# Output pass of a graph layer: loads and stores on two queues, and VectorE adding h in one tile of three

## The chip, the cores and the metric

The kernel runs on one core of one Trainium2 chip. The metric is device time in microseconds (us) of one execution; lower is better.

## The reference

There are 10000 nodes with 512 features and 5000 edges, sorted by destination, all float32. The reference computes

```
x1  = layernorm(x + message_sum(x, edge_attr))        # 64 paths of segment products, summed per node
agg = segment_sum(x1[src], dst);  h = where(indegree > 0, agg, x1)
h   = relu(h @ W.T + b)
h   = (h - mean(h)) * rsqrt(var(h) + eps) * gamma + beta     # over the nodes, per column
out = layernorm(x1 + h)                                # per row
```

The change touches the last two lines only. By then the column means and variances are known, and the batch norm is `h * factor + shift` with one factor and one shift per column.

## The kernel before

The nodes are cut into 79 tiles of 128 rows (the last has 16). Three passes run one after the other: messages and x1, the matrix product and the sums over edges, and the output pass, the only one that the change edits. When it begins, the unnormalized h of the nodes lies in SBUF in the arena (`zcols(n)` is the block of tile n), and x1 lies in HBM as `x1_d`. For each tile n the output pass does the following.

- GpSimd gathers the summed rows of those nodes that have edges from HBM into `zcols(n)` (L511, recorded at the helper's line L421). It issues 12 to 18 tiles ahead at first, and later when tile n - 6 has been scaled.
- SyncE loads x1 of the tile into one of six slots of `ring` (L353), and stores the finished tile from one of six buffers `out_rows` (L357).
- VectorE multiplies `zcols(n)` by the factor rows, which lie in the PSUM bank `p_misc` (L1094, semaphore `scaled`).
- TensorE sums three things in one of six PSUM banks `p_out`: x1 by a float32 identity (L640), the shift rows by a three-row bfloat16 product (L666), and the scaled h by a float32 identity again (L668, semaphore `res_ready`). Each float32 product shows as two matmul records.
- VectorE takes row statistics of that bank (L972, L976). ScalarE takes the root (L772), VectorE the reciprocal (L980) and the shift of the mean (L985), and ScalarE writes the normalized rows to `out_rows` (L820, semaphore `o_ready`).

The order on each engine is written out by hand. Each engine has a step for tile index j, and an instruction in the step may belong to a tile ahead. The VectorE step j is: multiply tile j+3, statistics of tile j+1, reciprocal and mean shift of tile j, aggregate of tile j+1. The ScalarE step j is: root of tile j+1, output of tile j. The TensorE step is one tile. The first tiles and the last are unrolled; those between run in a loop over groups of six, whose addresses come from registers. All engines are in order.

SyncE's step is what sets when x1 arrives. The load of tile j+4 (from tile 6 on it waits until tile j-2 has left its ring slot) stands ahead of a wait for the output of tile j and its store:

```
sp.wait_ge(S["res_ready"], n - X + 1)                                   # n = j + 4, X = 6
sp.dma_start(ring[0:rows, slot, :], drows(x1_d, n, rows))...            # L353
sp.wait_ge(S["o_ready"], n + 1)                                         # n = j
sp.dma_start(drows(out, n, rows), out_rows[slot][0:rows])...            # L357
```

So a load is also queued behind the output of the tile five before it.

Of the kernel before, what the change touches and what calls it, by code (L numbers as in the profile page):

```python
# [35 lines left out]
ALU = mybir.AluOpType  # L36
ACT = mybir.ActivationFunctionType
# [7 lines left out]
def build(nc, x, src, dst, edge_attr, coeffs, paths, W, b, gamma, beta, out):  # L45
# [27 lines left out]
    with es:  # L73
        def sb(name, shape, dt):
            return es.enter_context(nc.sbuf_tensor(name, shape, dt))

        def sem(name):
            return es.enter_context(nc.semaphore(name))
# [15 lines left out]
        def q_view(t, start, steps):  # L94
# [48 lines left out]
        ident = sb("ident", [P, P], F32)  # L143
# [9 lines left out]
        rstd = sb("rstd", [P, X], F32)  # L153
# [3 lines left out]
        out_rows = [xT[:, k, :, :].rearrange("p c q -> p (c q)") for k in range(2)] + [WT[:, 2, :], WT[:, 3, :],  # L157
                                                                                      acc[:, 0, :], acc[:, 1, :]]
# [6 lines left out]
        ones3 = WT[0:3, 1, P // 2:P].bitcast(BF16)  # L165
        shift3 = WT[0:3, 1, P:P + D // 2].bitcast(BF16)
# [27 lines left out]
        def p_edge(j, h):  # L194
# [3 lines left out]
        p_out = p_t + p_z + p_sum  # L198
# [12 lines left out]
            "square_total_out", "totals_turned", "var_ready", "diagonal_ready", "factor_rows", "parts_ready",  # L211
            "shift_rows", "shift_ready", "bn_loaded", "bn_root", "scaled", "res_ready", "nmr_ready", "o_ready",
            "carry0", "rank_step", "row_numbers", "rows_ready", "cols_psum", "same16_step", "same16_ready",
            "acc_zeroed", "negb_ready", "rows_v", "table_sent", "reloaded", "table_float", "away_ready", "table_clear",
        )}
        group_loaded = [sem(f"group_loaded{k}") for k in range(2)]
        x_loaded = [sem(f"x_loaded{k}") for k in range(X)]
# [9 lines left out]
        out_stored = [sem(f"out_stored{k}") for k in range(X)]  # L227


        def node_steps(eng, step, before, after, first=1):  # L230

            for n in range(-before, first * X):
                step(0, n)
            with eng.Fori(first, LAST_STEADY) as i:
                for s in range(X):
                    step(i, s)
            for n in range(LAST_STEADY * X, NT + after):
                step(0, n)

        def exists(i, j):  # L240
            return not isinstance(i, int) or 0 <= j < NT

        def tile(i, j):

            n = i * X + j
            rows = NREST if isinstance(i, int) and n == NFULL else P
            return n, j % X, i + j // X, rows

        def steady(i, n, least):

            return not isinstance(i, int) or n >= least

        def zcols(n):
            return zres[:, n * D:(n + 1) * D] if isinstance(n, int) else zres[:, bass.ds(n * D, D)]

        def col(t, n):
            return t[:, n:n + 1] if isinstance(n, int) else t[:, bass.ds(n, 1)]

        def drows(t, n, rows):
            return t[n * P:n * P + rows, :] if isinstance(n, int) else t[bass.ds(n * P, rows), :]  # L260
# [15 lines left out]
        def _(sp):  # L276
# [69 lines left out]
            sp.wait_ge(S["acc_ready"], NT + ET)  # L346

            def out_io(i, j):
                if exists(i, j + 4):
                    n, slot, use, rows = tile(i, j + 4)  # L350
                    if steady(i, n, X):
                        sp.wait_ge(S["res_ready"], n - X + 1)
                    sp.dma_start(ring[0:rows, slot, :], drows(x1_d, n, rows)).then_inc(x1_back[slot], 16)  # L353
                if exists(i, j):
                    n, slot, use, rows = tile(i, j)
                    sp.wait_ge(S["o_ready"], n + 1)
                    sp.dma_start(drows(out, n, rows), out_rows[slot][0:rows]).then_inc(out_stored[slot], 16)  # L357

            node_steps(sp, out_io, 4, 2)
            for slot in range(X):  # L360
                sp.wait_ge(out_stored[slot], 16 * len(range(slot, NT, X)))

# [153 lines left out]
        def _(pe):  # L516
# [120 lines left out]
            def take_x1(i, j):  # L637
                n, slot, use, rows = tile(i, j)
                pe.wait_ge(x1_back[slot], 16 * use + 16)
                pe.matmul(p_out[slot][0:rows, :], ident[0:rows, 0:rows], ring[0:rows, slot, :], start=True, stop=False)  # L640
# [18 lines left out]
            def residual(i, j):  # L659
                if exists(i, j):  # L660
                    n, slot, use, rows = tile(i, j)
                    if steady(i, n, X):
                        pe.wait_ge(S["o_ready"], n - X + 1)
                    if steady(i, n, 4):
                        take_x1(i, j)
                    pe.matmul(p_out[slot][0:rows, :], ones3[:, 0:rows], shift3, start=False, stop=False)  # L666
                    pe.wait_ge(S["scaled"], n + 1)
                    pe.matmul(p_out[slot][0:rows, :], ident[0:rows, 0:rows], zcols(n)[0:rows], start=False,  # L668
                              stop=True).then_inc(S["res_ready"], 1)

            node_steps(pe, residual, 0, 0)


        @block.scalar
        def _(act):
# [94 lines left out]
            def standard_deviation(n, slot, use, rows, done):  # L770
                act.wait_ge(S["mv_ready"], done + n + 1)
                act.activation(col(stdv, slot)[0:rows], col(mv, 2 * slot + 1)[0:rows], ACT.Sqrt,  # L772
                               bias=epsc[0:rows]).then_inc(S["std_ready"], 1)
# [38 lines left out]
            def out_acts(i, j):  # L812
                if exists(i, j + 1):
                    standard_deviation(*tile(i, j + 1), NT)
                if exists(i, j):
                    n, slot, use, rows = tile(i, j)
                    act.wait_ge(S["nmr_ready"], NT + n + 1)
                    if steady(i, n, X):
                        act.wait_ge(out_stored[slot], 16 * use)
                    act.activation(out_rows[slot][0:rows], p_out[slot][0:rows, :], ACT.Identity, scale=col(rstd, slot)[0:rows],  # L820
                                   bias=col(nmr, slot)[0:rows]).then_inc(S["o_ready"], 1)

            node_steps(act, out_acts, 1, 0)


        @block.vector
        def _(dve):
# [143 lines left out]
            def row_stats(slot, rows, rin):  # L971
                dve.bn_stats(stat6[0:rows, slot % 2, :], rin).then_inc(S["stats6"], 1)  # L972

            def mean_variance(slot, rows):

                dve.bn_aggr(mv[0:rows, 2 * slot:2 * slot + 2], stat6[0:rows, slot % 2, :]).then_inc(S["mv_ready"], 1)  # L976

            def reciprocal(n, slot, rows, done):
                dve.wait_ge(S["std_ready"], done + n + 1)
                dve.reciprocal(col(rstd, slot)[0:rows], col(stdv, slot)[0:rows]).then_inc(S["rstd_ready"], 1)  # L980

            def shift_of_mean(n, slot, rows, done):

                dve.wait_ge(S["rstd_ready"], done + n + 1)
                dve.scalar_tensor_tensor(col(nmr, slot)[0:rows], col(mv, 2 * slot)[0:rows], -1.0, col(rstd, slot)[0:rows],  # L985
                                         ALU.mult, ALU.mult).then_inc(S["nmr_ready"], 1)
# [84 lines left out]
            for c in range(KD):  # L1071
                last = dve.tensor_scalar(diagonal[:, c, :], ident[:], factor[:, c:c + 1], None, ALU.mult)
# [10 lines left out]


            def out_vec(i, j):
                if exists(i, j + 3):
                    n, slot, use, rows = tile(i, j + 3)
                    if not steady(i, n, X):
                        dve.wait_ge(h_patched[slot], 16)
                    elif not steady(i, n, 2 * X):  # L1090
                        dve.wait_ge(h_patched_early[slot], 16)
                    else:
                        dve.wait_ge(h_patched[slot], 16 * use)
                    dve.tensor_tensor(zcols(n)[0:rows], zcols(n)[0:rows], p_misc[0:rows, :], ALU.mult).then_inc(S["scaled"], 1)  # L1094
                if exists(i, j + 1):
                    n, slot, use, rows = tile(i, j + 1)
                    dve.wait_ge(S["res_ready"], n + 1)
                    row_stats(slot, rows, p_out[slot][0:rows, :])
                if exists(i, j):
                    n, slot, use, rows = tile(i, j)  # L1100
                    reciprocal(n, slot, rows, NT)
                if exists(i, j + 1):
                    dve.wait_ge(S["stats6"], NT + tile(i, j + 1)[0] + 1)
                if exists(i, j):
                    n, slot, use, rows = tile(i, j)
                    shift_of_mean(n, slot, rows, NT)
                if exists(i, j + 1):
                    n, slot, use, rows = tile(i, j + 1)
                    mean_variance(slot, rows)

            node_steps(dve, out_vec, 3, 0, first=2)


# [21 lines left out]
```

## Time and profile before

| | us |
|---|---|
| median of 3 runs | 916.79 |
| lowest and highest | 915.17 and 925.83 |
| the profiled execution, its own time | 916.84 |
| its span from first to last instruction | 915.0 |
| TensorE busy in the span | 631.2 (69%) |
| VectorE busy | 731.7 (80%) |
| ScalarE busy | 429.0 (47%) |
| GpSimd busy | 383.4 (42%) |

The span leaves out 1.84 us that the profiled execution's time has around it. Busy shares over the whole span mix three passes with different limits; the output pass fills the time from about 726 us to the end, so it must be read by windows of that stretch. DVE is VectorE, PE is TensorE, PEld its weight loads, ACT is ScalarE, POOL is GpSimd, SP or SPq is SyncE and its queue. `x_d` in a row is `x1_d`; `xT`, `WT` and `acc` written by L820 are the six output buffers; `p_t`, `p_z` and `p_sum`, two banks each, are `p_out`.

### The profile page before, as it was taken

To read this page: it belongs to the slowest core of one execution; us is meant where nothing else is said; L and a number is where in the kernel's file an instruction comes from. 1 tells how busy PE (TensorE), PEld (TensorE's weight loads), DVE (VectorE), ACT (ScalarE), POOL (GpSimd) and SP (SyncE) were. 2 spreads that over 40 slices of the span, in tenths; PEclk is the share of its full clock that TensorE was granted. 3 is DMA by queue.
4 is the path that set the end of the run, shared out by engine and by line. 5 is a ranking of instruction groups with operands and counts; after the bars stand their busy time and mean duration, and the time that the engine had idled before them with its cause. 6 is when DMAs were issued, how large, how long until landed. Compare 5 with 4: busy or idle time off the path is not lost.

```text
span 915.0 us, 14947 instructions
## 1 busy us (share of the span) xinstructions
PE 631.2 (69%) x2292; PEld 394.3 (43%) x2292; DVE 731.7 (80%) x1842; ACT 429.0 (47%) x976; POOL 383.4 (42%) x384
## 2 busy tenths in 40 slices
PE   0003203504526448899999898996999999999997
PEld 0002102303325336677777677773555423233332
DVE  3578999999977448999999889996777557677775
ACT  3002302321616246677667666774777234344444
POOL 4763856677563022223222222221555524444440
PEclk9999657966859679999999999998999989999999
DMA  6742706707417347667767766764889568888885
GB/s 237 210 119 84 215 1 192 246 23 212 135 49 236 132 154 234 228 240 245 243 238 245 235 221 232 245 216 160 253 270 284 169 218 262 267 275 279 275 278 189
DMA packets 96176, 188.69 MB, mean 206 GB/s; under 512 B 18026, under 2 KB 18232, under 8 KB 95742
## 3 DMA queue, kind: packets, MB, share of 16 engines
q1 hardware_dynamic: 69470, 130.01, 41.4%
q0 software_dynamic: 26656, 58.21, 22.0%
q14 instruction: 43, 0.35, 0.2%
q8 instruction: 7, 0.11, 0.1%
HBM read 129.16 MB, written 83.78 MB: 233 GB/s over the span
## 4 chain that ended last, share of the span: by engine, by line
PE 24%; DMA 20%; issue 20%; DVE 15%; DVEq 12%; ACT 5%; SPq 1%; POOL 1%; ACTq 1%; POOLq 0%
DVEq L939 8%; DMA ring<-sum,node_row 7%; DMA ring<-in_x 5%; DVE arena L939 5%; DMA ring<-z_d,cols_i 4%; DVEq L947 4%; DVE stat L972 3%; PE p_sum L668 3%; DVE acc L1030 3%; DVE arena L947 3%; DMA ring<-x_d 3%; PE p_sum L640 2%; PE p_t L668 2%; PE p_z L668 2%; ACT sq L776 2%
## 5 line engine op out<-in xcount | busy, mean ns | idle before, releaser
L939 DVE SCALAR_TENSOR_TENSOR arena<-arena 128x320 f32 (+1 forms) x320 | 153.8, 481 | 36.7 <-issue 14.2
L421 POOL DMA_INDIRECT ring<-sum,node_row x79 | 83.4, 1056 | 219.9 <-DMA ring<-in_x 197.2
L772 ACT ACTIVATE stdv<-mv,epsc 128x1 f32<-128x1 f32 (+1 forms) x158 | 46.5, 294 | 193.1 <-DVE mv L976 193.0
L947 DVE TENSOR_TENSOR arena<-arena 128x320 f32 (+1 forms) x320 | 133.6, 417 | 3.5 <-DVE arena L947 1.8
L588 PE MATMUL p_z<-W_hi,x_hi 128*128 128x512 f32 (+1 forms) x316 | 124.2, 393 | 0.0
L589 PE MATMUL p_z<-W_lo,x_hi 128*128 128x512 f32 (+1 forms) x316 | 124.2, 393 | 0.0
L421 POOL DMA_INDIRECT arena<-sum,node_row x79 | 78.7, 997 | 107.7 <-DVE arena L1094 88.3
L585 PE MATMUL p_z<-W_hi,x_lo 128*128 128x512 f32 (+1 forms) x316 | 92.8, 416 | 24.2 <-DVE x_lo L995 20.6
L547 PE MATMUL p_z<-ring,ident 128*128 128x256 f32 x80 | 25.4, 446 | 107.6 <-DMA ring<-in_x,cols_i 105.6
L547 PE MATMUL p_t<-ring,ident 128*128 128x256 f32 x80 | 27.4, 475 | 71.8 <-DMA ring<-in_x,cols_i 69.5
L585 PEld LDWEIGHTS p_z<-W_hi,x_lo 128*128 128x128 f32 (+1 forms) x316 | 53.4, 188 | 46.9 <-issue 39.5
L972 DVE BATCH_NORM_STATS2 stat<-ring 128x6 f32<-128x512 f32 (+1 forms) x79 | 54.3, 688 | 17.3 <-DMA ring<-sum,node_row 17.1
L547 PEld LDWEIGHTS p_z<-ring,ident 128*128 128x128 f32 x80 | 16.7, 221 | 114.0 <-issue 106.1
L588 PEld LDWEIGHTS p_z<-W_hi,x_hi 128*128 128x128 f32 (+1 forms) x316 | 59.5, 188 | 14.0
L589 PEld LDWEIGHTS p_z<-W_lo,x_hi 128*128 128x128 f32 (+1 forms) x316 | 59.4, 188 | 13.7
L755 ACT ACTIVATE ring<-ring,nmr,rstd 128x512 f32<-128x512 f32 (+1 forms) x79 | 64.9, 822 | 0.4 <-DVE nmr L985 0.4
L421 POOL DMA_INDIRECT ring<-z_d,cols_i x40 | 41.6, 1040 | 50.4 <-PE p_t L537 16.9
L421 POOL DMA_INDIRECT arena<-in_x,cols_i x40 | 40.1, 1002 | 50.7 <-DVEq L958 28.6
L1017 DVE TENSOR_TENSOR acc<-acc,sq 128x512 f32<-128x512 f32 (+1 forms) x79 | 54.6, 692 | 6.4 <-ACT sq L776 2.9
L1030 DVE SCALAR_TENSOR_TENSOR acc<-arena,noedge,acc 128x512 f32<-128x512 f32 (+1 forms) x79 | 58.8, 745 | 0.0
L776 ACT ACTIVATE sq<-arena,noedge 128x512 f32 (+2 forms) x79 | 57.2, 725 | 1.4 <-DVE arena L1006 1.4
L421 POOL DMA_INDIRECT ring<-in_x,cols_i x40 | 39.9, 998 | 41.4 <-PE p_z L537 26.3
(171 smaller groups left out, 1386.3 us busy)
## 6 DMA issues: line engine op xcount, KB each, us to landing
ring<-in_x SPq DMA_DIRECT2D x78, 256.0 KB, 2.7
x_d<-ring SPq DMA_DIRECT2D x78, 256.0 KB, 2.6
z_d<-arena SPq DMA_DIRECT2D x78, 256.0 KB, 2.0
ring<-x_d SPq DMA_DIRECT2D x78, 256.0 KB, 2.9
sum<-ring SPq DMA_DIRECT2D x60, 256.0 KB, 3.7
out<-xT SPq DMA_DIRECT2D x26, 256.0 KB, 2.7
out<-WT SPq DMA_DIRECT2D x26, 256.0 KB, 2.6
out<-acc SPq DMA_DIRECT2D x26, 256.0 KB, 2.6
```

Source lines behind the costliest of these rows:

```text
L421: pool.indirect_dma_start(dest, None, table, bass.IndirectOffsetOnAxis(index[0:rows, at:at + 1], 0), **bounds).then_inc(done, 16)
L547: pe.matmul(p_edge(j, h), ident0[:], ring[:, j % 4, halves[h]], start=True, stop=False)
L585: mm = pe.matmul(p_z[k][0:rows, :], x1_lo[:, c, 0:rows], W_hi[:, c, :], start=(c == 0), stop=False)
L588: pe.matmul(p_z[k][0:rows, :], x1_hi[:, k, c, 0:rows], W_hi[:, c, :], start=False, stop=False)
L589: mm = pe.matmul(p_z[k][0:rows, :], x1_hi[:, k, c, 0:rows], W_lo[:, c, :], start=False, stop=(c == KD - 1))
L668: pe.matmul(p_out[slot][0:rows, :], ident[0:rows, 0:rows], zcols(n)[0:rows], start=False, stop=True).then_inc(S["res_ready"], 1)
L755: act.activation(ring[0:rows, slot, :], ring[0:rows, slot, :], ACT.Identity, scale=col(rstd, slot)[0:rows], bias=col(nmr, slot)[0:rows]).t ...
L776: act.activation(sq[0:rows, par, :], rows_in, ACT.Square, scale=mask).then_inc(S["sq_ready"], 1)
L939: dve.scalar_tensor_tensor(prod[n % 4].rearrange("p (t s) -> p t s", s=EXT)[:, 0:size, :], part(x_src[k], src, size), coef[:, n:n + 1], pa ...
L947: dve.tensor_tensor(to, to, prod[n % 4].rearrange("p (t s) -> p t s", s=EXT)[:, 0:size, :], ALU.add).then_inc(S["path_step"], 1)
L972: dve.bn_stats(stat6[0:rows, slot % 2, :], rin).then_inc(S["stats6"], 1)
L1030: dve.scalar_tensor_tensor(acc[0:rows, 0, :], rows_in, mask, acc[0:rows, 0, :], ALU.mult, ALU.add).then_inc(S["acc_ready"], 1)
```

## The change

`by_vector(j)` is true for every third tile (j = 2, 5, 8 and so on). For these tiles TensorE leaves out the product L668; its sum of x1 and shift is ready after L666. VectorE adds that sum from PSUM to the scaled h in the arena, takes the statistics there, and ScalarE reads the arena in place of the bank. SyncE now only loads x1, with no offset, and waits only for the ring slot. The stores are issued by ScalarE: in its step j, after the root of tile j+1, it waits for its own output of tile j-1 and issues that tile's store.

```diff
+        def by_vector(j):
+            return j % 3 == 2
...
             def out_io(i, j):
-                if exists(i, j + 4):
-                    n, slot, use, rows = tile(i, j + 4)
+                if exists(i, j):
+                    n, slot, use, rows = tile(i, j)
                     if steady(i, n, X):
                         sp.wait_ge(S["res_ready"], n - X + 1)
                     sp.dma_start(ring[0:rows, slot, :], drows(x1_d, n, rows)).then_inc(x1_back[slot], 16)
-                if exists(i, j):
-                    n, slot, use, rows = tile(i, j)
-                    sp.wait_ge(S["o_ready"], n + 1)
-                    sp.dma_start(drows(out, n, rows), out_rows[slot][0:rows]).then_inc(out_stored[slot], 16)
-            node_steps(sp, out_io, 4, 2)
+            node_steps(sp, out_io, 0, 0)
...
-                    pe.matmul(p_out[slot][0:rows, :], ones3[:, 0:rows], shift3, start=False, stop=False)
-                    pe.wait_ge(S["scaled"], n + 1)
-                    pe.matmul(p_out[slot][0:rows, :], ident[0:rows, 0:rows], zcols(n)[0:rows], start=False,
-                              stop=True).then_inc(S["res_ready"], 1)
+                    last = pe.matmul(p_out[slot][0:rows, :], ones3[:, 0:rows], shift3, start=False, stop=by_vector(j))
+                    if not by_vector(j):
+                        pe.wait_ge(S["scaled"], n + 1)
+                        last = pe.matmul(p_out[slot][0:rows, :], ident[0:rows, 0:rows], zcols(n)[0:rows], start=False,
+                                         stop=True)
+                    last.then_inc(S["res_ready"], 1)
...
             def out_acts(i, j):
                 if exists(i, j + 1):
                     standard_deviation(*tile(i, j + 1), NT)
+                if exists(i, j - 1):
+                    n, slot, use, rows = tile(i, j - 1)
+                    act.wait_ge(S["o_ready"], n + 1)
+                    act.dma_start(drows(out, n, rows), out_rows[slot][0:rows]).then_inc(out_stored[slot], 16)
                 if exists(i, j):
...
-                    act.activation(out_rows[slot][0:rows], p_out[slot][0:rows, :], ACT.Identity, scale=col(rstd, slot)[0:rows],
+                    rows_in = zcols(n) if by_vector(j) else p_out[slot]
+                    act.activation(out_rows[slot][0:rows], rows_in[0:rows, :], ACT.Identity, scale=col(rstd, slot)[0:rows],
...
             def out_vec(i, j):
+                if by_vector(j + 1) and exists(i, j + 1):
+                    n, slot, use, rows = tile(i, j + 1)
+                    dve.wait_ge(S["summed"], 2 * use + slot // 3 + 1)
                 if exists(i, j + 3):
...
                     dve.tensor_tensor(zcols(n)[0:rows], zcols(n)[0:rows], p_misc[0:rows, :], ALU.mult).then_inc(S["scaled"], 1)
+                if by_vector(j + 2) and exists(i, j + 2):
+                    n, slot, use, rows = tile(i, j + 2)
+                    dve.wait_ge(S["scaled"], n + 1)
+                    dve.wait_ge(S["res_ready"], n + 1)
+                    dve.tensor_tensor(zcols(n)[0:rows], zcols(n)[0:rows], p_out[slot][0:rows, :], ALU.add
+                                      ).then_inc(S["summed"], 1)
                 if exists(i, j + 1):
                     n, slot, use, rows = tile(i, j + 1)
-                    dve.wait_ge(S["res_ready"], n + 1)
-                    row_stats(slot, rows, p_out[slot][0:rows, :])
+                    if by_vector(j + 1):
+                        row_stats(slot, rows, zcols(n)[0:rows])
+                    else:
+                        dve.wait_ge(S["res_ready"], n + 1)
+                        row_stats(slot, rows, p_out[slot][0:rows, :])
```

## Rows read from the trace of the kernel before

**Rows 1.** Windows of the output pass: each engine's busy us (count), clock, DMA share, GB/s.

```profile
735.00:755.00 20.00, 17.84 (x34) 5.57 (x32) 10.61 (x33) 6.83 (x14) 4.39 (x6) 0.83 0.67 224
...
875.00:895.00 20.00, 19.72 (x44) 6.60 (x44) 14.17 (x44) 8.70 (x18) 8.32 (x9) 1.00 0.88 280
```

**Rows 2.** TensorE in the loop, from 815 us: start, us, what it ran.

```profile
815.13 1.02 PE L640 MATMUL p_t<-ring,ident 128*128 128x512 f32 x2
816.08 0.38 PE L666 MATMUL p_t<-WT 3*128 3x512 bf16 x1
816.39 1.13 PE L668 MATMUL p_t<-arena,ident 128*128 x2
817.36 1.02 PE L640 MATMUL p_z<-ring,ident 128*128 128x512 f32 x2
```

**Rows 3.** Groups of instructions, 740 to 910 us: busy, mean ns; idle before.

```profile
L421 POOL DMA_INDIRECT arena<-sum,node_row x62 | 61.8, 996 | 92.7 <-DVE arena L1094 87.7 <-issue 5.1
L1094 DVE TENSOR_TENSOR arena<-arena,p_misc 128x512 f32 x60 | 41.3, 688 | 3.1 <-issue 2.8
...
L972 DVE BATCH_NORM_STATS2 stat<-p_sum 128x6 f32<-128x512 f32 x25 | 17.5, 699 | 19.0 <-PE p_sum L668 19.0
```

**Rows 4.** TensorE and SyncE's queue, 728 to 743 us.

```profile
728.05 1.12 PE L668 MATMUL p_t<-arena,ident 128*128 128x512 f32 x2
...
733.13 1.02 PE L640 MATMUL p_sum<-ring,ident 128*128 128x512 f32 x2
...
733.22 0.43 SPq L353 DMA_DIRECT2D ring<-x_d  x1
...
737.68 2.08 PE L640 MATMUL p_sum<-ring,ident 128*128 128x512 f32 x2 [2.16 <-DMA ring<-x_d]
...
742.09 1.91 PE L640 MATMUL p_t<-ring,ident 128*128 128x512 f32 x2
```

**Rows 5.** SyncE's queue and TensorE, 757 to 762 us.

```profile
757.10 0.35 SPq L357 DMA_DIRECT2D out<-WT  x1
...
757.69 0.34 SPq L353 DMA_DIRECT2D ring<-x_d  x1
...
761.83 0.67 PE L640 MATMUL p_z<-ring,ident 128*128 128x512 f32 x1 [0.71 <-DMA ring<-x_d]
```

**Rows 6.** VectorE while it doesn't wait, 733 to 735 us.

```profile
733.32 0.65 DVE L1094 TENSOR_TENSOR arena<-arena,p_misc 128x512 f32<-128x512 f32 x1
733.89 0.69 DVE L972 BATCH_NORM_STATS2 stat<-p_z 128x6 f32<-128x512 f32 x1
...
734.92 0.66 DVE L1094 TENSOR_TENSOR arena<-arena,p_misc 128x512 f32<-128x512 f32 x1
```

**Rows 7.** VectorE at a turn of its loop, 871 us.

```profile
870.97 0.69 DVE L1094 TENSOR_TENSOR arena<-arena,p_misc 128x512 f32 x1 [0.31 <-issue]
```

**Rows 8.** Windows of 6 us, columns as in rows 1.

```profile
736.00:742.00 6.00, 4.32 (x5) 1.39 (x6) 1.15 (x5) 0.96 (x2) 3.42 (x4) 0.62 0.96 328
778.00:784.00 6.00, 5.27 (x13) 1.54 (x11) 3.82 (x12) 1.92 (x4) 2.99 (x3) 1.00 0.94 302
```

**Rows 9.** DMA queues, 740 to 910 us: packets, MB, share of 16 engines.

```profile
q1 hardware_dynamic: 20688, 37.64, 68.8%
q0 software_dynamic: 5059, 6.53, 11.2%
```

**Rows 10.** ScalarE in the loop, from 816 us.

```profile
816.48 0.29 ACT L772 ACTIVATE stdv<-mv,epsc 128x1 f32<-128x1 f32 x1 [1.37 <-DVE mv L976]
816.68 0.76 ACT L820 ACTIVATE acc<-p_sum,nmr,rstd 128x512 f32<-128x512 f32 x1
```

**Rows 11.** SyncE's loads of x1: issue ns min/median/max, first and last start.

```profile
L353 SPq DMA_DIRECT2D ring<-x_d x79: 337/338/724, 716.5 to 904.1; - x79
```

**Rows 12.** Its stores: us from issue to landing.

```profile
DMA to landing us min/median/max: 1.6/2.7/6.3
```

**Rows 13.** TensorE's last tile, 908 us.

```profile
908.13 1.03 PE L640 MATMUL p_t<-ring,ident 16*16 16x512 f32 x2
```

More of the change, by code:

```diff
@@ L213, in build @@
             "carry0", "rank_step", "row_numbers", "rows_ready", "cols_psum", "same16_step", "same16_ready",
-            "acc_zeroed", "negb_ready", "rows_v", "table_sent", "reloaded", "table_float", "away_ready", "table_clear",
+            "acc_zeroed", "negb_ready", "rows_v", "table_sent", "reloaded", "table_float", "away_ready", "table_clear", "summed",
         )}
@@ L819, in out_acts @@
                         act.wait_ge(out_stored[slot], 16 * use)
-                    act.activation(out_rows[slot][0:rows], p_out[slot][0:rows, :], ACT.Identity, scale=col(rstd, slot)[0:rows],
+                    rows_in = zcols(n) if by_vector(j) else p_out[slot]
+                    act.activation(out_rows[slot][0:rows], rows_in[0:rows, :], ACT.Identity, scale=col(rstd, slot)[0:rows],
                                    bias=col(nmr, slot)[0:rows]).then_inc(S["o_ready"], 1)
-            node_steps(act, out_acts, 1, 0)
+            node_steps(act, out_acts, 1, 1)
         @block.vector
```

## The prediction

> **What bounds the kernel now.** I read the windows of the output pass first, then one period of TensorE, then what breaks that period, and last how much room the other engines and the DMA engines have.
>
> The reader is to see in the windows that from 875 to 895 us TensorE is busy 19.72 of 20 us, VectorE 14.17, ScalarE 8.70 and GpSimd 8.32, with the DMA engines 0.88 busy at 280 GB/s [rows 1]. TensorE's own timeline gives the period: 0.95 us from the x1 product to the shift product, 0.31 from there to the h product, 0.97 from there to the next tile, 2.23 in all [rows 2]. VectorE's statistics wait for that h product (19.0 us over 25 tiles of one pair of banks), and GpSimd's gathers wait for VectorE's multiply, which is only pacing [rows 3]. So TensorE sets the pass, with two exceptions.
>
> The first is the start. Tile 4's x1 product runs at 733.13, tile 5's only at 737.68, after 2.16 us idle, because its load went out at 733.22, behind tile 0's output [rows 4]. After this idle time TensorE runs at its lower level: the product of 1.02 us takes 2.08, which is 1.2 in place of 2.4 GHz, and the granted clock is 0.83 over the window from 735 [rows 1, 4]. The second is small stalls of the same kind: the load at 757.69 stands behind the store of 757.10, and tile 14's product waits 0.71 us for it until 761.83, 4.1 us after the issue [rows 5]. Tile 6 starts at 742.09 and tile 78 at 908.13 [rows 4, 13]: 72 periods in 166.04 us, where 72 x 2.23 would be 160.56. The stalls, with the slow first periods, are the other 5.5.
>
> **The change part by part.** The sum is made as: when tile 6 starts, 72 periods, the tail.
>
> *TensorE.* One tile in three loses the step of 0.97 us: 1.26 in place of 2.23. Three tiles take 2 x 2.23 + 1.26 = 5.72, so TensorE alone would go at 1.91 per tile.
>
> *VectorE.* While it waited for nothing, a step took 1.60 us, from the multiply at 733.32 to the next at 734.92 [rows 6]. In the loop the multiply takes 0.69 in place of 0.65, there is an idle 0.31 at a turn of six tiles [rows 6, 7], and address work of a few hundredths; I take 1.70. The add is an operation that this pass doesn't have. The nearest row is the multiply, two arrays of 128x512 with one in PSUM: 0.57 from its start to the next start [rows 6] at the least, 0.69 in full [rows 3] at the most; it can't be below nothing, as VectorE is in order. I take 0.69, a third per tile: 1.70 + 0.23 = 1.93. Ends: 1.60 + 0.19 = 1.79 and 1.93 + 0.1. The statistics of these tiles read SBUF in place of PSUM, which I cost at nothing.
>
> The add also brings a wait: in step j it wants tile j+2's sum of x1 and shift, where before only tile j+1's was wanted. Behind it stand the statistics of tile j+1, the reciprocal of tile j and so its output, and the next multiply that TensorE waits for. Its cost lies between 0 and one TensorE tile, 2.23 us in three tiles. I take 0: that sum needs no multiply, only x1 and the bank, TensorE may run up to the multiply of tile j+3, and at 1.91 it is the faster of the two. At the start, tile 2's sum comes about 1 us after VectorE wants it; tile 6's multiply, before at 734.92 [rows 6], then comes near 736.5, and TensorE needs it near 737.9.
>
> *ScalarE.* From root to output it takes 0.20, the output 0.76 [rows 10]. An issue from ScalarE is not in the trace. The nearest row is SyncE's: 0.34 usually, 0.72 at the longest [rows 11]; as the upper bound I take a wait until the store has landed, 2.7 [rows 12]; nothing below zero, since the instruction is added. With 0.35 its step is 0.20 + 0.35 + 0.76 = 1.31, under 1.93, so it is hidden under VectorE. Behind the issue stand the output of tile j and the root of tile j+2; the reciprocal that needs this root comes only after the next multiply and statistics. The wait for its own output of tile j-1 is over when the root of tile j+1 can begin. Stores go out about one step later than now; their buffer is wanted six tiles, some 12 us, later, and they land in at most 6.3 [rows 12].
>
> *SyncE.* The load of tile n now waits only for the ring slot, that is tile n-6's sum; TensorE wants it five tiles later, 9.6 us at 1.93. The late load of rows 5 took 4.1. So these stalls go unless landing times double. At the start six loads go out at once, and tile 6's follows tile 0's sum, ready at about 729.2 [rows 4]. Tile 5 then follows tile 4 directly, and tile 6 starts at 733.13 + 2.23 + 1.26 = 736.6 in place of 742.09, with no idle stretch ahead of a slow clock.
>
> *What is late next: the DMA engines.* A tile moves 0.524 MB of x1 and output (two of 128x512 words), and 6.53 MB of gathered rows over 62 gathers [rows 3, 9] make 0.105: 0.629 MB. At 1.93 us that is 326 GB/s. From 740 to 910 us 44.17 MB kept them busy for 68.8 + 11.2 = 80% [rows 9], so a full share would be 325 GB/s, or 1.94 us per tile. A mixed stretch has reached 328 at a share of 0.96, another 302 at 0.94 [rows 8].
>
> The Trainium skill, "DMA: Bandwidth & Descriptors", section "Issuing engines are not separate DMA queues", speaks against the part on the queues: all issuers share the 16 DMA engines, and several issuers save only issue time. In this trace that time is 0.34 per transfer, already hidden; what is late is a load behind a wait, and the rule doesn't exclude that moving the wait helps. By the rule alone the late loads would stay (a rival below).
>
> *The sum.* TensorE 1.91, VectorE 1.93 and the DMA engines 1.94 come within 0.03 of each other, so they can't all run full. The ends are 1.91 (nothing lost) and 0.629 MB at 302 GB/s, 2.08. I take 2.00, the middle. 736.6 + 72 x 2.00 = 880.6. The tail from tile 78's start to the end is 915.0 - 908.13 = 6.9 [rows 13]; the last tile is no vector tile and its last store only changes its issuer, so it stays: 887.5. With the 1.8 us of the profiled execution around its span: **889.3 us**. That execution took 916.84, and the median of the runs is 916.79, so nothing is to be shifted. Of the 27.5 us, 5.5 come from the start and 22 from the periods (166.0 to 144).
>
> **The rivals.**
>
> *DMA bound.* Queues fill and the rate stays between the 280 GB/s of now and the 302 of one good stretch: 2.25 to 2.08 us per tile, 907 to 895, 902 in the middle. For it: three bounds lie together and the share is 0.88 already. Against: 328 GB/s in a mixed stretch, and 280 is what TensorE asks for now.
>
> *The queues bring nothing.* Loads stay late: tile 6 starts at 742.09 - 0.97 = 741.1, and a period is 1.93 + 5.5/72 = 2.01: 741.1 + 144.7 + 6.9 + 1.8 = 894.5. Against: rows 4 and 5 show the load behind the store. This is the rule of the skill taken alone.
>
> *TensorE's floor.* VectorE's step is near its lower end, and the period is 1.91: 736.6 + 137.5 + 8.7 = 882.8. For it: steps of 1.60 in rows 6.
>
> *Slower: ScalarE blocked by its stores.* If an issue holds the in-order ScalarE until the store has landed, its step is 0.96 + 2.7 = 3.66 and the time 736.6 + 263.5 + 8.7 = 1009. It decides from a period of 1.93, an issue of 0.97; it is slower than now from an issue of 1.42. Against: the longest of 79 loads held SyncE 0.72.
>
> **How the numbers follow.** Chances: the forecast, periods of 1.94 to 2.07 (885 to 894), 0.52; DMA bound 0.20, a third of that under the line of 2%; queues bring nothing 0.08; TensorE's floor 0.13; blocked ScalarE 0.04; something small that keeps it within 2%, 0.03. A measurement of this kernel tells about 2% from no change; the line is 898.4. Faster: 0.52 + 0.08 + 0.13 + 0.07 = 0.80. Same: 0.13 + 0.03 = 0.16. Slower: 0.04. The range runs from 881, the floor less 1 to 2 us for start and tail, to 903, past the middle of the DMA case.
>
> **What would show it.** Right: tile 5's product directly behind tile 4's, with clock 1.00 in the window from 735; no wait of TensorE for x1; L668 with two thirds of its count; VectorE near 1.9 busy of 2.0, and the gap ahead of its statistics nearly gone; a DMA share of 0.95 or more; an issue of 0.35 on ScalarE. Wrong: a long wait ahead of the add, TensorE idle for the DMA of x1 again, a clock under 1 in the loop, or ScalarE's queue held by its stores.

## The result, and the profile after

The changed kernel took 890.11 us (median of four runs, 887.79 to 896.2) where the kernel before took 915.98 beside it: a ratio of 0.972, interval 0.967 to 0.977. The forecast was 889.3, so it is faster by about the amount that was forecast. The terms behind it were not all right, though: in the profiled execution the pass starts 1.3 us later and its tail is 2.5 us longer than forecast, and of the three bounds behind the forecast period two were too low and one too high.

The profiled execution took 892.42 us with a span of 890.8, which leaves 1.6 around it. The next three views answer to the windows, to the start and to the loop of before [rows 1, 2, 4, 5].

Windows of the output pass of the changed kernel; columns are the time, PE, PEld, DVE, ACT and POOL busy us with counts, the granted clock, the DMA share, GB/s:

```profile
735.00:755.00 20.00, 19.63 (x45) 6.48 (x44) 18.66 (x60) 11.92 (x23) 7.42 (x8) 1.00 0.92 308
...
775.00:795.00 20.00, 19.39 (x45) 6.17 (x43) 17.64 (x54) 10.31 (x20) 9.73 (x10) 1.00 0.95 323
...
815.00:835.00 20.00, 19.41 (x44) 6.35 (x44) 17.87 (x55) 10.76 (x21) 9.93 (x10) 1.00 0.97 314
...
855.00:875.00 20.00, 19.64 (x44) 6.45 (x44) 18.03 (x55) 10.88 (x21) 8.87 (x9) 1.00 0.96 310
```

TensorE is no longer the only full engine: VectorE went from 14.2 of 20 us to 17.6 to 18.7, ScalarE from 8.7 to 10.3 to 11.9, the DMA engines from 0.88 at 280 GB/s to 0.92 to 0.97 at 308 to 323 in these windows. The clock is 1.00 from 735 on, where it was 0.83.

TensorE's timeline at the start, tiles 0 (its h product), 4, 5 and 6 (their x1 products):

```profile
730.07 1.13 PE L669 MATMUL p_t<-arena,ident 128*128 128x512 f32 x2
...
734.00 1.02 PE L640 MATMUL p_sum<-ring,ident 128*128 128x512 f32 x2
...
735.71 1.12 PE L669 MATMUL p_sum<-arena,ident 128*128 128x512 f32 x2 [0.37 <-DVE arena L1104]
736.67 1.02 PE L640 MATMUL p_sum<-ring,ident 128*128 128x512 f32 x2
...
737.94 1.12 PE L640 MATMUL p_t<-ring,ident 128*128 128x512 f32 x2
```

Tile 5 now follows tile 4 without a wait for x1 (2.67 after it, as tile 4's h product at 735.71 waits 0.37 for the multiply), and tile 6 starts 7.9 us after tile 0's h product; before, it was 14.0 [rows 4]. The forecast had 8.6. That tile 0 comes 2.0 us later than before has two other sources: 1.0 of it is there before the pass begins (the column sums of the accumulator start at 717.58 in place of 716.56), and the other 1.0 is a stretch of TensorE at half clock, told at the end.

TensorE and VectorE around a vector tile in the loop; bracketed is the idle time ahead and what ended it:

```profile
799.50 1.02 PE L640 MATMUL p_t<-ring,ident 128*128 128x512 f32 x2
...
799.90 0.69 DVE L1104 TENSOR_TENSOR arena<-arena,p_misc 128x512 f32 x1
...
801.65 0.69 DVE L1104 TENSOR_TENSOR arena<-arena,p_misc 128x512 f32 x1
801.73 1.02 PE L640 MATMUL p_z<-ring,ident 128*128 128x512 f32 x2
...
803.00 1.12 PE L640 MATMUL p_z<-ring,ident 128*128 128x512 f32 x2
...
803.79 0.69 DVE L1104 TENSOR_TENSOR arena<-arena,p_misc 128x512 f32 x1 [0.35 <-issue]
...
804.40 0.68 DVE L1109 TENSOR_TENSOR arena<-arena,p_z 128x512 f32 x1
...
804.64 1.12 PE L669 MATMUL p_z<-arena,ident 128*128 x2 [0.20 <-DVE arena L1104]
...
805.59 1.02 PE L640 MATMUL p_sum<-ring,ident 128*128 128x512 f32 x2
...
806.20 0.69 DVE L1104 TENSOR_TENSOR arena<-arena,p_misc 128x512 f32 x1
```

The four x1 products stand 2.23, 1.27 and 2.59 apart: the vector tile (801.73) is the short one. VectorE's multiplies stand 1.75, 2.14 and 2.41 apart, with an idle 0.35 at the turn of the loop, and TensorE's next h product waits 0.20 for the multiply. So VectorE sets the pace here. Over six tiles its multiplies advance by 12.09 us, 2.015 per tile, and from tile 6 to tile 78 (737.94 to 881.37) the mean period is 143.43 / 72 = 1.992: the first 21 tiles still run at TensorE's own 1.945, while the lead of VectorE's multiplies lasts.

When SyncE's loads land (us after the issue), what they wait for (us in all, times, longest), and what a store costs ScalarE (issue ns min/median/max):

```profile
DMA to landing us min/median/max: 2.5/4.8/6.9
```

```profile
SPq L357 <- PE p_t L669: 38.1, 23, 2.1
...
SPq L357 <- PE p_z L666: 6.7, 11, 0.8
```

```profile
L820 ACTq DMA_DIRECT2D out<-acc x26: 338/338/359, 743.7 to 887.4; - x26
```

Loads take 4.8 us to land in place of 2.9, and yet no instruction of TensorE waits for x1 in the loop any more. They wait only for the ring slot (the sum of six tiles before). A store holds ScalarE 0.34 us, as it held SyncE.

TensorE's last tile, VectorE's last add and the statistics of tiles 76 and 77, and the last output and store:

```profile
881.37 1.03 PE L640 MATMUL p_t<-ring,ident 16*16 16x512 f32 x2
...
881.88 0.67 DVE L1109 TENSOR_TENSOR arena<-arena,p_sum 128x512 f32<-128x512 f32 x1
...
882.47 0.68 DVE L979 BATCH_NORM_STATS2 stat<-p_sum 128x6 f32<-128x512 f32 x1
...
883.49 0.66 DVE L979 BATCH_NORM_STATS2 stat<-arena 128x6 f32<-128x512 f32 x1
...
887.84 0.77 ACT L827 ACTIVATE xT<-p_t,nmr,rstd 16x512 f32<-16x512 f32 x1 [0.47 <-ACT acc L827]
888.64 0.35 ACTq L820 DMA_DIRECT2D out<-xT  x1
```

From there to the end it is 9.4 us, where it was 6.9 [rows 13].

### The profile page after: what moved, and what is told of

The parts are those of the page before. It is cut to its first block, busy times and chain, and to the rows that moved or that the text cites. A ratio compares the mean times of both kernels' runs of the same rounds, so it can differ in the third digit from the quotient of the medians.

```text
span 890.8 us, 15008 instructions
## 1 busy us (share of the span) xinstructions
PE 607.0 (68%) x2240; PEld 386.9 (43%) x2240; DVE 744.5 (84%) x1868; ACT 438.1 (49%) x976; POOL 383.2 (43%) x384
## 4 chain that ended last, share of the span: by engine, by line
DVE 26%; issue 22%; DMA 18%; DVEq 13%; PE 13%; ACT 5%; SPq 1%; POOL 1%; ACTq 0%; POOLq 0%
DVEq L946 8%; DVE stat L979 8%; DMA ring<-sum,node_row 8%; DMA ring<-in_x 7%; DVE arena L946 5%; DVEq L954 4%; PE p_tab L607 3%; DVE arena L954 3%; DVE acc L1037 3%; DVE arena L1104 2%; PE p_t L537 2%; PE p_z L537 2%; DMA ring<-z_d,cols_i 2%; DVE arena L1109 2%; ACT sq L778 2%
## 5 line engine op out<-in xcount | busy, mean ns | idle before, releaser
L1104 DVE TENSOR_TENSOR arena<-arena,p_misc 128x512 f32 (+2 forms) x79 | 53.3, 677 | 6.3 <-issue 3.3
```

## The experiments

The kernel before had a median of 916.0, 923.2, 916.2 and 919.4 us on the chips that were used, so times are compared by their ratio to the kernel before on the same chip, and the pass itself by its own trace: the period (x1 product of tile 6 to that of tile 78, by 72) and the tail (from there to the end of the span). Two profiles each of the change and of one_queue_order agree to 0.1 us in 72 periods and in the tail; the two of half_unrolled differ by 1.2 us in the periods (1.938 and 1.921).

| kernel | period us | tail us | ratio to before |
|---|---|---|---|
| before | 2.306 | 6.9 | 1 |
| the change | 1.992 | 9.4 | 0.972 (0.967 to 0.977) |
| queues_alone | 2.232 | 8.0 | 0.984 (0.981 to 0.987) |
| vector_alone | 2.951 | 8.3 | 1.045 (1.042 to 1.048) |
| lead_five | 2.227 | 7.6 | 0.993 (0.989 to 0.997) |
| one_queue_order | 1.992 | 7.9 | 0.966 (0.964 to 0.968) |
| vector_unrolled | 1.945 | 9.1 | 0.962 (0.960 to 0.964) |
| order_unrolled | 1.945 | 7.6 | 0.968 (0.962 to 0.973) |
| half_unrolled | 1.938 | 8.8 | 0.966 (0.961 to 0.971) |
| half_no_gathers | 1.900 | 9.1 | one run |
| half_no_multiply | 1.802 | 7.6 | one run |

**The queues alone (queues_alone).**

```diff
         def by_vector(j):
-            return j % 3 == 2
+            return False
```

> Only the part on the queues: SyncE loads, ScalarE stores, and no vector tiles. Theory (what was late was a load queued behind a wait): tile 5 follows tile 4 at once, no wait for x1, TensorE at 2.23 us per tile; tile 6 at 737.6, 72 x 2.23 = 160.6, tail and frame 8.7: 907 us. Rival (issuers share the DMA engines, so another issuer brings nothing): 916 us with the stalls still there.

The period is 2.232, TensorE's own grid of 2.23 without a stall, and the time 910.73 against 923.19, a gain of 12 where 9 were expected. The ratio is 0.984. A window of it, columns as above:

```profile
745.00:765.00 20.00, 20.00 (x46) 6.88 (x45) 14.37 (x46) 9.56 (x19) 5.74 (x6) 1.00 0.88 276
```

TensorE is busy for all 20 us. So the part on the queues does what its theory said: it takes out the stalls, and no more can be had from it, since TensorE is then full.

**The vector tiles alone (vector_alone).** SyncE's step and ScalarE's are put back as they were before the change; the rest stays. Against the changed kernel:

```diff
-                if exists(i, j):
-                    n, slot, use, rows = tile(i, j)
+                if exists(i, j + 4):
+                    n, slot, use, rows = tile(i, j + 4)
...
+                if exists(i, j):
+                    n, slot, use, rows = tile(i, j)
+                    sp.wait_ge(S["o_ready"], n + 1)
+                    sp.dma_start(drows(out, n, rows), out_rows[slot][0:rows]).then_inc(out_stored[slot], 16)
...
-                    act.wait_ge(S["o_ready"], n + 1)
-                    act.dma_start(drows(out, n, rows), out_rows[slot][0:rows]).then_inc(out_stored[slot], 16)
```

> Only the part on the engines: one tile in three is added by VectorE, and SyncE's loads and stores stay as before the change. Theory (the two parts need each other): a load goes out only behind the output five tiles before it, so five tiles can't take less than landing 4.1 us, TensorE's tile 2.2, and statistics to output 4.5, in all 10.8 to 11.5 us, or 2.2 to 2.3 per tile: 908 to 916 us, with waits for x1 at most tiles. Rival (the parts add up): 2.0 per tile with the start stall kept, 895 to 898 us.

Both missed: 966.28 us, slower than before by 4.5%, with a period of 2.951. The windows, and one ring of the wait:

```profile
755.00:775.00 20.00, 15.92 (x27) 4.42 (x28) 10.80 (x33) 6.24 (x13) 3.98 (x4) 0.83 0.55 179
...
835.00:855.00 20.00, 16.76 (x29) 5.13 (x29) 12.46 (x37) 6.99 (x15) 6.99 (x7) 0.76 0.64 202
```

```profile
824.60 0.69 DVE L1109 TENSOR_TENSOR arena<-arena,p_z 128x512 f32 x1 [2.20 <-PE p_z L670]
...
826.60 0.78 ACT L827 ACTIVATE xT<-p_t,nmr,rstd 128x512 f32<-128x512 f32 x1
...
827.55 0.35 SPq L361 DMA_DIRECT2D out<-xT  x1
...
828.10 0.34 SPq L357 DMA_DIRECT2D ring<-x_d  x1
...
830.89 1.10 PE L644 MATMUL p_sum<-ring,ident 128*128 128x512 f32 x2 [1.46 <-ACT WT L827]
...
832.41 0.69 DVE L1109 TENSOR_TENSOR arena<-arena,p_sum 128x512 f32 x1 [1.92 <-PE p_sum L670]
```

The add of a vector tile (824.60) had waited 2.20 us for that tile's sum. Behind it in VectorE's order stand the statistics and the reciprocal that the output of the tile two before needs (826.60). Its store goes at 827.55, and only then the load of the tile three after the first (828.10), which lands 2.7 us later, just before that tile's x1 product starts (830.89). (The row's bracket names ScalarE's output of 830.08, but the count that TensorE needs there was reached with earlier outputs; the load is what comes last.) Its sum frees the next add at 832.41. That is a ring of three tiles in 7.81 us, here at full clock: 2.00 from the add to the output, 1.50 to the load's issue, 2.79 to that x1 product, 1.52 to the next add. In the mean it takes 3 x 2.951 = 8.85, with the clock at 0.76 to 0.91 in most windows. My expectation counted five tiles to a ring, because it left the add's wait out.

**One tile more of lead (lead_five).** The ring theory was tested by one change in vector_alone, the lead of the loads.

```diff
-                if exists(i, j + 4):
-                    n, slot, use, rows = tile(i, j + 4)
+                if exists(i, j + 5):
+                    n, slot, use, rows = tile(i, j + 5)
...
-            node_steps(sp, out_io, 4, 2)
+            node_steps(sp, out_io, 5, 2)
```

> The kernel with vector tiles alone, whose SyncE step loads tile j+5 in place of j+4 ahead of the store of tile j; nothing else. Theory (with a load four tiles ahead, load, add, output two tiles back, store and the next load close a ring of three tiles that takes 7.8 us or more; one tile more makes it a ring of four): 7.8 / 4 = 1.95 to 8.85 / 4 = 2.21 us per tile against 2.95, 140 to 159 us for 72 tiles, 0.97 to 0.99 of the kernel before. Rival (the stores on SyncE's queue or the add itself are the cost, not the lead): 2.6 per tile or more, slower than the kernel before.

The period fell to 2.227, just above the upper end, and far under the rival's 2.6. The ratio of 0.993 is a little above the 0.97 to 0.99 expected; a stall at the start was left, 3.19 us of TensorE's idle time ahead of tile 6's x1 product. One round of its loop:

```profile
807.99 0.69 DVE L1109 TENSOR_TENSOR arena<-arena,p_z 128x512 f32 x1
...
809.99 0.78 ACT L827 ACTIVATE xT<-p_t,nmr,rstd 128x512 f32<-128x512 f32 x1
...
811.50 0.36 SPq L357 DMA_DIRECT2D ring<-x_d  x1
...
815.39 1.13 PE L644 MATMUL p_t<-ring,ident 128*128 128x512 f32 x2 [0.66 <-DMA ring<-x_d]
...
821.52 0.69 DVE L1109 TENSOR_TENSOR arena<-arena,p_z 128x512 f32 x1 [0.31 <-PE p_z L670]
```

The ring is still there, but it is not quite the ring of four that I expected, though 4 x 2.227 = 8.91 lies near the 8.85 of the ring of three. The load behind the add's output is now that of the tile four ahead, which is no vector tile; it took 3.89 us from its issue to the x1 product, and the next vector tile stands two tiles behind it. So the round shown closes after six tiles and 13.53 us, 2.26 per tile. VectorE's adds wait 16 us in all from 755 to 905 us, where they waited 51 from 755 to 955 in vector_alone. So the add's wait is a cost, and the lead of the loads is what shortens it.

**Order or issuer (one_queue_order).** The change, but ScalarE issues nothing, and SyncE does both:

```diff
-                if exists(i, j):
-                    n, slot, use, rows = tile(i, j)
+                if exists(i, j + 6):
+                    n, slot, use, rows = tile(i, j + 6)
...
+                if exists(i, j - 2):
+                    n, slot, use, rows = tile(i, j - 2)
+                    sp.wait_ge(S["o_ready"], n + 1)
+                    sp.dma_start(drows(out, n, rows), out_rows[slot][0:rows]).then_inc(out_stored[slot], 16)
```

> The changed kernel with both loads and stores on SyncE, in another order: in its step j it loads tile j+6 (once tile j has left the slot) and then stores tile j-2, whose output is done by then; ScalarE issues nothing. Theory (the order matters, not the issuer): 890 us like the changed kernel, within 3. Rival (the second queue itself matters): loads late again, 900 us or more.

The period is the same 1.992, and the tail is 1.5 us shorter (7.9), since ScalarE's last outputs don't take turns with issues. So the second queue is not needed: what matters is that a load no longer stands behind a wait that is not yet over. By the section "Issuing engines are not separate DMA queues" of the Trainium skill's page "DMA: Bandwidth & Descriptors", another issuer saves issue time only; the trace agrees, with 0.34 us per store moved from one engine to the other and no change of the period.

**VectorE written out (vector_unrolled).**

```diff
-            node_steps(dve, out_vec, 3, 0, first=2)
+            for n in range(-3, NT):
+                out_vec(0, n)
```

> The changed kernel with VectorE's output pass written out in place of its loop of six tiles, so that addresses are fixed; same instructions otherwise. Theory (VectorE's step is the bound at 12.09 us for six tiles, 0.4 of it the turn of the loop): its steps become 1.60, 1.60 and 2.20, TensorE is next at 1.945 per tile, 72 x 0.05 to 0.07 = 4 to 5 us: 885 to 886. Rival (the DMA engines are the bound): 890, unchanged.

The period fell to 1.945, and the ratio is 0.962. VectorE around an add, and a window:

```profile
818.97 0.66 DVE L1104 TENSOR_TENSOR arena<-arena,p_misc 128x512 f32<-128x512 f32 x1
...
820.64 0.65 DVE L1104 TENSOR_TENSOR arena<-arena,p_misc 128x512 f32<-128x512 f32 x1
...
822.31 0.65 DVE L1104 TENSOR_TENSOR arena<-arena,p_misc 128x512 f32<-128x512 f32 x1
823.17 0.69 DVE L1109 TENSOR_TENSOR arena<-arena,p_z 128x512 f32<-128x512 f32 x1 [0.22 <-PE p_z L666]
...
824.80 0.66 DVE L1104 TENSOR_TENSOR arena<-arena,p_misc 128x512 f32<-128x512 f32 x1
```

```profile
780.00:800.00 20.00, 20.00 (x45) 6.75 (x46) 18.09 (x55) 11.21 (x22) 10.55 (x11) 1.00 0.97 326
```

Now the add waits 0.22 for TensorE's sum (L666), and TensorE is busy 20.00 of 20: the bound has gone from VectorE to TensorE. That the DMA engines went on to 326 GB/s by this alone speaks against them as the bound of the changed kernel.

**Both, and every second tile (order_unrolled, half_unrolled, half_no_gathers, half_no_multiply).** order_unrolled joins the last two edits; half_unrolled adds to it the lines below; the last two leave work out of half_unrolled, and each ran once: half_no_gathers leaves out the gathers and VectorE's waits for them, half_no_multiply VectorE's multiply of h by the factor.

```diff
-            return j % 3 == 2
+            return j % 2 == 1
...
-                    dve.wait_ge(S["summed"], 2 * use + slot // 3 + 1)
+                    dve.wait_ge(S["summed"], 3 * use + slot // 2 + 1)
```

> The kernel with loads and stores on SyncE in the new order (load tile j+6, store tile j-2) and VectorE's output pass written out without a loop. Theory (the two add up): TensorE's period of 1.945 and the shorter tail of about 7.9 us: 1.5 to 2 us faster than the kernel written out with ScalarE's stores, ratio to before about 0.960. Rival (with one queue the loads are late at the faster pace): 2.0 per tile, ratio 0.966.

> As the kernel with the new order and VectorE written out, but every second tile is added by VectorE in place of every third. Theory (TensorE 3.60 for two tiles, 1.80; VectorE 2 x 1.60 + 0.60 = 3.80 for two, 1.90): VectorE binds at 1.90, 72 x 0.045 = 3 us faster than with every third. Rival (the DMA engines bind at 1.94): no faster than with every third, with waits for x1 or for the gathered rows.

> As the kernel with every second tile, but the gathers of summed rows into h and the waits for them are left out, so nodes with edges keep their rows without the messages; 0.105 of 0.629 MB per tile less to move. Theory (VectorE binds): still 1.90 per tile. Rival (the DMA engines bind): if the kernel with every second tile stands at 1.94 or above, this one falls to VectorE's 1.90 or below.

> As the kernel with every second tile on VectorE, but the multiply of h by the factor is left out, so h isn't scaled; VectorE has 0.57 us less per tile, 1.33, and TensorE's need is 1.80. DMA theory (a full share of 325 GB/s is 1.94 us per tile): the period stays at 1.9 or above, with waits for x1, the gathered rows or the stores. Rival (the DMA engines have room left): TensorE's 1.80, at a rate near 349 GB/s.

order_unrolled kept both gains in its trace, 1.945 and a tail of 7.6; its ratio, 0.968, lies nearer the 0.966 of the rival than the 0.960 of the theory, and its interval doesn't tell them apart. half_unrolled's period is 1.938, not 1.90, and without the gathers it is 1.900. That looks like the DMA engines, but the rows say otherwise; VectorE's mean shift (the shift of the mean), 780 to 860 us, of half_unrolled and then of half_no_gathers (busy us, mean ns of one, idle before):

```profile
L992 DVE SCALAR_TENSOR_TENSOR nmr<-mv,rstd 128x1 f32<-128x1 f32 x41 | 7.8, 189 | 4.3
```

```profile
L985 DVE SCALAR_TENSOR_TENSOR nmr<-mv,rstd 128x1 f32<-128x1 f32 x42 | 6.7, 160 | 4.7 <-DVE rstd L980 0.5
```

No instruction of VectorE waits for a transfer in either; with the gathers the mean shift takes 189 ns in place of 160 in the mean and holds what follows. In most of half_unrolled's loop VectorE's shorter step, the one without an add, takes 1.67 us in place of 1.60, which comes to 0.035 per tile there, near the 0.038 between the two periods. And half_no_multiply, where VectorE has room, runs at TensorE's 1.80:

```profile
750.00:770.00 20.00, 20.00 (x46) 6.34 (x44) 13.91 (x50) 11.48 (x23) 11.44 (x12) 1.00 1.00 346
770.00:790.00 20.00, 20.00 (x45) 6.55 (x45) 14.63 (x53) 10.72 (x22) 10.63 (x12) 1.00 1.01 354
```

TensorE is full, and the DMA engines move 346 to 354 GB/s at a share of 1.00 to 1.01. So 1.94 per tile was no bound of theirs.

**The three versions side by side (changed_again, order_again, half_again), on one chip.** They are the changed kernel, one_queue_order and half_unrolled.

> The changed kernel once more, so that it stands beside the two next ones on one chip: ratio to before about 0.971.

> Loads and stores on SyncE in the new order, vector tiles as in the change. Theory (the order matters, not the issuer; ScalarE's issues only lengthen the tail, 9.4 against 7.9 us): 1 to 2 us faster than the changed kernel. Rival (no difference): within 0.5 us.

> New order, VectorE written out, every second tile added by VectorE. Theory (72 x (1.992 - 1.938) = 4 us from the period, about 1 from the tail): 4 to 5 us faster than the changed kernel. Rival (no difference): within 1 us.

The ratios are 0.9685 (0.9659 to 0.9712), 0.9709 (0.9679 to 0.9740) and 0.9684 (0.9648 to 0.9720). The traces repeat the first ones (1.992 with a tail of 9.5, 1.992 with 7.9, 1.921 with 8.8), so from tile 6 on half_again is 143.39 + 9.46 - 138.32 - 8.79 = 5.7 us shorter than the changed kernel, but the medians are 891.58, 891.51 and 889.78, and the runs of one kernel spread over 8 to 11 us. So order_again's expected 1 to 2 us and half_again's 4 to 5 us did not come out: the medians differ from the changed kernel's by 0.1 and 1.8 us. In the two profiles of the changed kernel the spread is not from the loop: they differ by 5.4 us in span (890.8 and 896.2), their tile 6 by the same 5.4 (737.94 and 743.35), and the column sums ahead of the pass already by 3.8 (717.58 and 721.36). Neither of the two is shown to be faster than the changed kernel as a whole. vector_unrolled's ratio lies lowest, 0.962, but it was not run beside the changed kernel, and order_unrolled, in its trace 1.5 us shorter than vector_unrolled from tile 6 on, has 0.968 on another chip.

## Why the prediction came out as it did

| term | forecast | the profiled execution |
|---|---|---|
| tile 6 starts | 736.6 | 737.9 |
| 72 periods | 144.0 | 143.4 |
| tail | 6.9 | 9.4 |
| around the span | 1.8 | 1.6 |
| sum | 889.3 | 892.4 |

The median of 890.11 is 0.8 us from the forecast, the profiled execution 3.1, and the four runs spread over 8.4, so that it came as close as 0.8 is luck.

*What bounds the kernel before* was right: the queues alone give a pass of pure 2.23 periods.

*The start* was right in mechanism and within 0.7 us once counted from tile 0, but two things in it were left out of the sum. Tile 2 is a vector tile too, so tile 4's x1 product comes 3.93 us after tile 0's h product in place of 5.08; and tile 4 then takes 2.67 in place of 2.23, since its h product waits for the multiply. That the sum's 736.6 is 1.3 early is due to tile 0, which comes 2.0 later.

*TensorE's floor* of 1.91 was too low by 0.04: the x1 product behind a shift product starts 1.27 after the last in place of 1.26, and its own step to the next shift product is 1.05 in place of 0.95 (803.00 to 804.05 in the trace). So three tiles take 2.23 + 1.27 + 2.33 = 5.83 in place of 5.72. vector_unrolled and order_unrolled show the floor, 1.945.

*VectorE's step* was mis-sized: 1.93 was forecast, 2.015 measured. I took 1.60 + 0.10 + 0.23, with the turn of the loop inside the 0.10. But the plain step in the loop is 1.70 without the turn, and the turn's 0.44 per six tiles (I had read 0.31) comes on top; the add is 0.70 as forecast, and one step in six is 1.75. Six plain steps, two adds, the turn and that 0.05 are the 12.09. vector_unrolled shows that this was the bound: with fixed addresses the same instructions let the period fall to TensorE's.

*The DMA engines' 1.94* was wrong. I scaled 260 GB/s at a share of 0.80 up to a full share. half_no_multiply ran at 1.802 and 346 to 354 GB/s in the windows shown. With it falls the rival "DMA bound"; the changed kernel itself passed its ceiling of 302 with 323.

*The period of 2.00* therefore came out for a reason other than the one given, and its closeness to 1.992 is luck: not three bounds that hinder each other, of which I took the middle between the ends, but VectorE's own 2.015 after a head of 21 tiles at TensorE's 1.945. Two of the signs that I named as right were not all there: VectorE is 1.8 busy of 2.0, and the DMA share from 740 to 880 us is 0.93, under 0.95.

*The add's wait*, costed at 0, was 0 in the loop of the changed kernel: from 740 to 880 us the list of waits has 0.2 us ahead of the add in all, and that for VectorE's own multiply. But it was the largest risk in the change: vector_alone shows what it costs where the loads have a lead of four tiles, 2.9 us more per three tiles than in the changed kernel, some of it by a lower clock. The prediction's upper end for the wait, 2.23 us in three tiles, lies under that; it didn't follow the wait round to the next load. The rival that I had on the slow side, ScalarE held by its stores, was the wrong place: 0.34 per issue, as SyncE's rows said.

*The queues bring nothing* fell with queues_alone. That the order of the waits did it, and not the second queue, is what one_queue_order shows.

*The tail* was missed by 2.5 us. I kept 6.9 from a pass in which TensorE comes last; now VectorE is the last: when TensorE starts tile 78, it still has the add of tile 77, which is a vector tile, and the statistics of tiles 76 and 77 to do (881.88, 882.47 and 883.49; before, only the statistics of 77). Of the 2.5 us, 1.5 are ScalarE's issues between its last outputs, as the two kernels without them show (7.9 against 9.4, 7.6 against 9.1). That VectorE's work makes the other 1.0 is read from the trace and was not tried by itself.

## What to carry to other kernels

When one in-order queue carries loads and stores, ask what a load waits for that it doesn't need: reordering the waits bought the same period as a second queue. When work moves from the bound engine to the next one, add up that engine's step as it runs in its loop, with the turn, and follow the new wait round to the load that feeds it, counting how many tiles the ring holds: the same vector tiles made the kernel 4.5% slower with loads four tiles ahead and added to the gain with six. A DMA share of 0.95 is not yet a bound: look for an instruction that waits for a transfer.

## What was not expected of the hardware

A share of 1.00 was not the 325 GB/s that the share of before scales to: the DMA engines moved 260 GB/s at 0.80 before, 306 at 0.93 in the changed kernel and 346 to 354 at 1.00 to 1.01 in half_no_multiply, and although a load's landing went from 2.9 to 4.8 us, TensorE did not wait for one.

In the changed kernel's profile TensorE ran at 1.2 GHz ahead of the pass, from 724 to 727 us:

```profile
721.00:724.00 3.00, 3.00 (x21) 2.51 (x22) 0.54 (x3) 0.20 (x1) 2.39 (x3) 0.97 0.95 333
724.00:727.00 3.00, 3.00 (x9) 1.71 (x8) 2.13 (x12) 0.10 (x1) 2.39 (x3) 0.50 0.51 156
```

The columns are those of the windows above. Ahead of it stood 32 matmul records of one column each. The same instructions ran at 2.4 GHz in the profiles of the kernel before, of queues_alone and of one_queue_order (a granted clock of 1.00), and at the lower level again in vector_unrolled. It is not the kernel that decides: order_again, the same kernel as one_queue_order, fell to 0.68 from 723 to 726 us. In the changed kernel it cost about 1 us; why it falls in some executions only stays open.

VectorE's mean shift of 128 values took 0.16 us without the gathers; beside them, in half_unrolled, 27 of 78 took 0.23, although none of its operands comes from a gather. Whether GpSimd's work or the transfers lengthen it was not tried.
